# Two bilinear graph spreads on one core: row gathers replaced by weight blocks of a 128x128 node grid

### Which function is being tuned?

```python
def _spmm(edge_val, edge_row, edge_col, x, n):
    gathered = edge_val[:, None] * x[edge_col]
    return jax.ops.segment_sum(gathered, edge_row, num_segments=n)
Lf = _spmm(edge_val, edge_row, edge_col, features, n)
inter_feature = Lf * features
inter_part1 = (Lf + features) @ W1 + b1
Li = _spmm(edge_val, edge_row, edge_col, inter_feature, n)
inter_part2 = Li @ W2 + b2
return inter_part1 + inter_part2
```

### What was edited?

Before the sort, the edges are surveyed: the kernel finds where each destination window begins in the edge list, and whether the list is in order. For each of the 49 destination windows it loads a run of 4608 edges and ranks the edges in each cell of (destination window, source window). A matmul of one-hots puts each edge's code and weight at a slot of its cell: 128 slots, with one spare cell a window for the overflow of the diagonal. The grid is unpacked into four tables and stored. If all edges fit, a branch at the top of the program takes the layers with the grid, otherwise the layers of before; both are compiled.

In the layers with the grid each spread goes over 49 source windows with 50 cells each, in groups of five. VectorE makes the one-hot of the source, GpSimd the one-hot of the destination times the weight, TensorE multiplies the two into a 128x128 weight block in PSUM, ScalarE copies five blocks to SBUF, and TensorE multiplies each with the destination window's nodes and sums in PSUM. The first spread also counts relations by a matmul of eight columns per cell. The blocks are built anew in the second spread. The node tables for these gathers are no longer stored. The sort by source stays, for the last layer.

```diff
...
+def survey_edges(nc, k, grid, src, dst, etype, ew):
...
+        @block.vector
+        def _(v):
+            c = Chain(v, chain)
...
+            c.step(nc.vector.tensor_copy(node[:], raw["dst"][:]))
+            c.step(nc.vector.tensor_scalar(below[:], bound[:], node[:, 0:1], None, ALU.is_gt))
+            v.sem_inc(compared, 1)
+            c.step(nc.vector.tensor_tensor(tmp[:, 0:COLS_REAL - 1], node[:, 0:COLS_REAL - 1], node[:, 1:COLS_REAL],
+                                           ALU.is_gt))
+            c.step(nc.vector.tensor_reduce(falls[:, 0:1], tmp[:, 0:COLS_REAL - 1], AX, ALU.add))

...
+            c.did(nc.vector.tensor_scalar(nat[:, :, 1], node[:], 1.0, None, ALU.add))
+            c.step(nc.vector.tensor_copy(nat[:, :, 2], weight[:]))
...
+def fill_grid(nc, k, grid):
...
+        @block.sync
+        def _(sp):
+            for i in range(REAL_WIN):
+                if i % 7 == 0:
+                    sp.reg_load(regs, grid.first[0:1, i:i + 7])
+                first = sp.snap(regs[i % 7], min_val=0, max_val=EDGES - SPAN)
+                if i >= 2:
+                    sp.wait_ge(loaded, i - 1)
+                    sp.wait_ge(ranked, i - 1)
+                sp.dma_start(edge[:, i % 2].rearrange("p c w -> p (c w)"),
+                             grid.natural[bass.ds(first, SPAN), :].rearrange("(p c) w -> p (c w)", p=P)
+                             ).then_inc(came[i % 2], 16)
+            sp.wait_ge(came[0], 16 * ((REAL_WIN + 1) // 2))
+            sp.wait_ge(came[1], 16 * (REAL_WIN // 2))
+        @block.gpsimd
+        def _(pool):
...
+            for i in range(REAL_WIN):
+                b = i % 2
+                pool.wait_ge(ranked, i + 1)
+                if i >= 2:
+                    pool.wait_ge(moved, i - 1)
+                for q in range(WORDS):
+                    last = nc.gpsimd.tensor_tensor(cargo[:, b, :, q, :], at_cell[:, b],
+                                                   edge[:, b, :, 1 + q:2 + q].broadcast_to([P, RUN, CELLS]), ALU.mult)
+                last.then_inc(loaded, 1)
+        @block.tensor
+        def _(pe):
+            def prefix(i):
+                pe.wait_ge(counted, i + 1)
+                if i >= 2:
+                    pe.wait_ge(kept, i - 1)
+                nc.tensor.matmul(ps_base[:, i % 2, 0:REAL_WIN], k.before[:], total[:, i % 2], start=True, stop=True)
+                nc.tensor.matmul(ps_sum[0:1, i % 2, 0:REAL_WIN], k.ones[:, 0:1], total[:, i % 2],
+                                 start=True, stop=True).then_inc(based, 1)
+            prefix(0)
+            for i in range(REAL_WIN):
+                b = i % 2
+                if i + 1 < REAL_WIN:
+                    prefix(i + 1)
+                pe.wait_ge(loaded, i + 1)
+                for c in range(RUN):
+                    last = nc.tensor.matmul(ps_grid[:, b, 0:WORDS * CELLS], at_rank[:, b, c, :],
+                                            cargo[:, b, c].rearrange("p w s -> p (w s)"),
+                                            start=c == 0, stop=c == RUN - 1)
+                last.then_inc(moved, 1)
+        @block.scalar
+        def _(act):
+            for i in range(REAL_WIN):
+                b = i % 2
+                act.wait_ge(based, i + 1)
+                nc.scalar.copy(sizes[:, i, :], ps_sum[0:1, b, 0:REAL_WIN])
+                act.wait_ge(moved, i + 1)
+                nc.scalar.copy(grid.raw[:, i].rearrange("p w s -> p (w s)"), ps_grid[:, b, 0:WORDS * CELLS]
+                               ).then_inc(kept, 1)
+        @block.vector
+        def _(v):
+            c = Chain(v, chain)
+            c.step(nc.vector.memset(cum[:], 0.0))
+            def count(i):
+                b = i % 2
+                v.wait_ge(came[b], 16 * (i // 2 + 1))
+                c.step(nc.vector.tensor_scalar(key[:, b], edge[:, b, :, 0], -float(P * i), None, ALU.add))
+                c.step(nc.vector.tensor_tensor(mine[:, b], key[:, b].unsqueeze(1).broadcast_to([P, REAL_WIN, RUN]),
+                                               k.count[:, 0:REAL_WIN].unsqueeze(2).broadcast_to([P, REAL_WIN, RUN]),
+                                               ALU.is_equal))
+                hits = mine[:, b].rearrange("p s c -> p (s c)")
+                c.step(nc.vector.tensor_tensor_scan(cum[:, b, 1:1 + REAL_WIN * RUN], hits, hits, 0.0,
+                                                    ALU.add, ALU.max))
+                ends = cum[:, b].rearrange("p (s c) -> p s c", c=RUN)[:, :, 0]
+                c.step(nc.vector.tensor_sub(total[:, b], ends[:, 1:CELLS], ends[:, 0:REAL_WIN]))
+                v.sem_inc(counted, 1)
+            count(0)
+            for i in range(REAL_WIN):
+                b = i % 2
+                if i + 1 < REAL_WIN:
+                    count(i + 1)
+                v.wait_ge(based, i + 1)
+                ends = cum[:, b].rearrange("p (s c) -> p s c", c=RUN)[:, :, 0]
+                c.step(nc.vector.tensor_sub(base[:], ps_base[:, b, 0:REAL_WIN], ends[:, 0:REAL_WIN]))
+                c.step(nc.vector.tensor_tensor(place[:], cum[:, b, 1:1 + REAL_WIN * RUN].rearrange(
+                    "p (s c) -> p s c", c=RUN), base[:].unsqueeze(2).broadcast_to([P, REAL_WIN, RUN]), ALU.add))
+                c.step(nc.vector.tensor_mul(place[:], place[:], mine[:, b]))
+                c.step(nc.vector.tensor_reduce(rank[:], place[:].rearrange("p s c -> p c s"), AX, ALU.add))
+                c.step(nc.vector.tensor_scalar(over[:], rank[:], float(P), None, ALU.is_gt))
+                c.step(nc.vector.scalar_tensor_tensor(rank[:], over[:], -float(P), rank[:], ALU.mult, ALU.add))
+                c.step(nc.vector.scalar_tensor_tensor(cell[:], key[:, b], -float(SPARE), over[:], ALU.add, ALU.mult))
+                c.step(nc.vector.tensor_sub(cell[:], key[:, b], cell[:]))
+                if i >= 2:
+                    v.wait_ge(moved, i - 1)
+                c.did(nc.vector.tensor_tensor(at_rank[:, b], rank[:].unsqueeze(2).broadcast_to([P, RUN, P]),
+                                              k.count1[:].unsqueeze(1).broadcast_to([P, RUN, P]), ALU.is_equal))
+                c.step(nc.vector.tensor_tensor(at_cell[:, b], cell[:].unsqueeze(2).broadcast_to([P, RUN, CELLS]),
+                                               k.count[:, 0:CELLS].unsqueeze(1).broadcast_to([P, RUN, CELLS]),
+                                               ALU.is_equal))
+                v.sem_inc(ranked, 1)
+            v.wait_ge(kept, REAL_WIN)
+            v.wait_ge(cleared, 2)
+            c.step(nc.vector.tensor_tensor(sizes[:], sizes[:], room[:], ALU.is_gt))
+            c.step(nc.vector.tensor_reduce(grid.bad[:, 1:2], sizes[:].rearrange("p a b -> p (a b)"), AX, ALU.add))
+            c.step(nc.vector.tensor_add(grid.bad[:, 0:1], grid.bad[:, 0:1], grid.bad[:, 1:2]))
+            c.step(nc.vector.tensor_scalar(k.in_order[:], grid.bad[:, 0:1], 0.0, None, ALU.is_equal))
+def unpack_grid(nc, k, grid):
...
+        @block.vector
+        def _(v):
+            c = Chain(v, chain)
+            def turned(to, of):
+                c.did(nc.vector.tensor_copy(to[:, :, 0:REAL_WIN], of[:, :, 0:REAL_WIN].rearrange("p d s -> p s d")))
+                c.step(nc.vector.tensor_copy(to[:, :, SPARE], of[:, :, SPARE]))
+            turned(named[3], grid.raw[:, :, 0, :])
+            turned(named[2], grid.raw[:, :, 1, :])
+            c.step(nc.vector.tensor_scalar(code[:], named[3][:], -1.0, None, ALU.add))
+            c.step(nc.vector.tensor_scalar(empty[:], named[3][:], 0.0, NOWHERE, ALU.is_equal, ALU.mult))
+            for n, shift in ((0, 0), (1, 7)):
+                if shift:
+                    c.step(nc.vector.tensor_scalar(part[:], code[:], shift, P - 1, ALU.arith_shift_right,
+                                                   ALU.bitwise_and))
+                else:
+                    c.step(nc.vector.tensor_scalar(part[:], code[:], P - 1, None, ALU.bitwise_and))
+                c.step(nc.vector.tensor_tensor(named[n][:], part[:], empty[:], ALU.add))
+            c.step(nc.vector.tensor_scalar(part[:], code[:], 14, None, ALU.arith_shift_right))
+            c.step(nc.vector.tensor_copy(named[3][:], part[:]))
+            v.sem_inc(made, 1)
+        @block.sync
+        def _(sp):
+            sp.wait_ge(made, 1)
+            for n in range(4):
+                sp.dma_start(grid.by_src[n], named[n][:].rearrange("p a b -> p (a b)")).then_inc(wrote, 16)
+            sp.wait_ge(wrote, 64)
+def sort_grid(nc, k, grid, src, dst, etype, ew):
+    with ExitStack() as ctx:
+        m = Mem(nc, ctx, "grid")
+        grid.raw = m.sb("raw", [P, REAL_WIN, WORDS, CELLS])
+        grid.first = m.sb("first", [1, CELLS], I32)
+        grid.bad = m.sb("bad", [1, 2])
+        survey_edges(nc, k, grid, src, dst, etype, ew)
+        fill_grid(nc, k, grid)
+        unpack_grid(nc, k, grid)
+TG = 5
+TGS = CELLS // TG
+HELD = 5
+def each_window(eng, body):
+    body(0, 0)
+    with eng.Fori(0, (REAL_WIN - 1) // 2) as i:
```

(266 more changed lines are left out.)

366 lines of the change are left out of this document (231 added, 135 removed).

### What does the profiler show before the change?

The page is one execution under the profiler, slowest core; times in us unless marked ns, Lnnn a source line. Parts: engine busy times, 40 slices in busy tenths (PEclk is TensorE's granted clock), DMA queues, the critical chain, the costliest instruction groups (busy, mean ns, idle before and its releaser), DMA issues. The chain is left out here.

```text
span 18112.8 us, 235947 instructions
## 1 busy us (share of the span) xinstructions
PE 10014.8 (55%) x53012; PEld 7226.8 (40%) x53013; DVE 9923.6 (55%) x25599; ACT 1418.9 (8%) x2786; POOL 12541.0 (69%) x13073
## 2 busy tenths in 40 slices
PE   0199998771899997632333333333344444555554
PEld 0044444661344446622333323333344444355554
DVE  5877777882677778844333333333455555444444
ACT  0010011220101102210000000000000000111110
POOL 0377777776677777775777767777477777277776
PEclk9999999996555558975665555555666666655555
DMA  0233333330333333311111131111433332222123
GB/s 24 32 108 110 108 108 101 107 107 23 98 110 108 108 102 107 106 49 52 52 51 52 51 50 52 52 52 52 48 70 70 70 70 70 75 50 50 50 50 47
DMA packets 1013494, 1290.78 MB, mean 71 GB/s; under 512 B 529464, under 2 KB 732428, under 8 KB 1013270
## 3 DMA queue, kind: packets, MB, share of 16 engines
q0 software_dynamic: 391808, 692.60, 17.2%
q1 hardware_dynamic: 577814, 595.84, 11.0%
q10 hardware_dynamic: 43776, 1.26, 0.1%
HBM read 993.61 MB, written 289.76 MB: 71 GB/s over the span
## 5 line engine op out<-in xcount | busy, mean ns | idle before, releaser
L1083 POOL DMA_INDIRECT spread_rows<-nodes,spread_slot_index x3456 | 3380.9, 978 | 1259.3 <-issue 1051.1
L818 POOL DMA_INDIRECT maxima_rows<-gat_rows,maxima_slot_index x3456 | 3262.4, 944 | 1297.3 <-issue 963.2
L1165 PE MATMUL spread_ps_sum<-spread_msg,spread_hot 128*128 128x136 f32 (+1 forms) x6912 | 1654.2, 433 | 3249.1 <-DVE spread_msg L1294 1769.1
L1165 PEld LDWEIGHTS spread_ps_sum<-spread_msg,spread_hot 128*128 128x128 f32 x6912 | 1538.6, 330 | 3364.6 <-issue 3364.6
L1083 POOL DMA_INDIRECT mean_rows<-nodes,mean_slot_index x1728 | 1913.8, 1108 | 702.0 <-issue 526.2
L890 DVE TENSOR_REDUCE maxima_tile_best<-maxima_ps_z 128x4 f32<-128x512 f32 x3456 | 2352.8, 681 | 10.3 <-PE maxima_ps_z L871 9.6
L1083 POOL DMA_INDIRECT relate_rows<-nodes,relate_slot_index x1728 | 1766.3, 1022 | 848.0 <-issue 525.6
L584 POOL DMA_INDIRECT rec_s<-attend_scatter_out,attend_scatter_where x1616 | 1814.2, 1123 | 711.2 <-issue 390.0
L868 PE MATMUL maxima_ps_z<-top_ident,maxima_hide 128*128 128x512 bf16 x3456 | 2085.0, 603 | 182.9 <-issue 154.6
L871 PE MATMUL maxima_ps_z<-maxima_scores,top_pick 12*128 12x128 bf16 x13824 | 2081.6, 302 | 0.0
L1199 DVE TENSOR_TENSOR spread_hot<-top_count,top_sorted_s 128x1024 f32<-128x1024 f32 x432 | 529.3, 1226 | 2756.5 <-DMA spread_rows<-nodes,spread_slot_index 2753.3
(11 more groups left out here) (251 smaller groups left out, 12092.8 us busy)
## 6 DMA issues: line engine op xcount, KB each, us to landing
gat_edges<-maxima_rows SPq DMA_DIRECT2D x432, 528.0 KB, 2.8
attend_rows<-gat_edges SPq DMA_DIRECT2D x432, 528.0 KB, 3.5
maxima_rows<-gat_rows,maxima_slot_index POOLq DMA_INDIRECT x3456
spread_rows<-nodes,spread_slot_index POOLq DMA_INDIRECT x3456
mean_attrs<-in_edge_attr SPq DMA_DIRECT2D x864, 64.0 KB
mean_rows<-nodes,mean_slot_index POOLq DMA_INDIRECT x1728
relate_rows<-nodes,relate_slot_index POOLq DMA_INDIRECT x1728
rec_s<-attend_scatter_out,attend_scatter_where POOLq DMA_INDIRECT x1616
```

The source lines that it names most:

```text
L818: nc.gpsimd.indirect_dma_start(rows[:, s, t, :], None, k.gat_rows, At(slot_index[:, s, t:t + 1], 0)).then_inc(gathered[s], 16)
L1083: nc.gpsimd.indirect_dma_start(rows[:, s, t, :], None, table, At(slot_index[:, s, t:t + 1], 0)).then_inc(gathered[s], 16)
L1165: last = nc.tensor.matmul(sums(b, t // 2), hot[:, s, t, :], msg[:, b, t, :], start=t % 2 == 0, stop=t % 2 == 1)
```

### What were the times without the change?

| what | value |
|---|---|
| median of 3 runs | 18087.93 us (18083.71 to 18128.47) |
| span of the profiled execution, first to last instruction | 18112.8 us |
| busy share: TensorE, VectorE, ScalarE, GpSimd | 55%, 55%, 8%, 69% |
| mean granted TensorE clock, share of full speed | 0.689 |
| VectorE idle at the start until the edge arrays have landed | 127.8 us |
| DMA | 1013494 packets, 1290.78 MB, mean 71 GB/s |

### What was expected?

GpSimd's gathers were taken to bound the two spreads; removing them (4640 us) and two table stores (60) from 18088 us and adding 1080 fill, 260 edge and grid handling and 3030 passes gave 17760 us. Predicted 17750 us, between 17200 and 18700.

### Did it help?

The kernel now needs 9.5% more time.

The changed kernel took 19811.81 us (median of 4 runs, 19790.83 to 19825.54) against 18085.82 us for the kernel before, a ratio of 1.0947 with a 95% interval of 1.0931 to 1.0963. It is slower by 1726 us, and it lies near the time that the prediction gave for the other side.

The account below looks back on a forecast made before the run.

Parts of the forecast that it names:

- the other side: Whole kernel: TensorE waits for GpSimd or PSUM copies, clock near 0.57, passes about 5000 us, time near 19700 us; slower 0.19.
- The sum of 17760 us: Whole kernel: 18088 - 4640 - 60 (two node tables no longer stored) + 1080 + 260 + 3030 us.
- the forecast 3030 us: Both passes over the grid: 1660 us for the first, which counts relations too, and 1370 us for the second.
- GpSimd's gathers of node rows set the pace of the spreads, and the change removes them.: Two spreads before the change: 3456 gathers, 978 ns each and 364 ns until the next, together 4640 us, are removed.
- GpSimd's one-hot costs about what its 285 ns select costs, so it stays below TensorE.: Passes over the grid: GpSimd's one-hot per cell, priced by its 285 ns select, stays below TensorE's time.
- TensorE needs 0.26 us a matmul and its clock rises.: Passes: TensorE, nearly always busy, bounds them with a pair of f32 matmuls per cell at 0.26 us; 2.8 us a group.
- The fill takes 1080 us.: Filling the grid: VectorE needs 22 us for each of 49 windows, 1080 us; GpSimd's products and TensorE's matmuls fit beneath.
- Surveying the edges, unpacking the grid and reloading it take 260 us.: New stages around the fill: reading the edges once more, unpacking and reloading the grid, estimated at 260 us.

### Why was the prediction wrong?

The main cause: the grid costs 1805 us to build, and the two spreads, which were to pay for it, won only 127 us, because GpSimd's one-hots took nearly as long as the gathers they replaced. With the destination one-hot and two small copies made by VectorE, and nothing else changed, the kernel took 18122 us in place of 19812, the same as before the change (ratio 1.0011, 0.9995 to 1.0028). In the profiles the bilinear layer alone became 1629 us shorter, so nearly all of the 1726 us lost hang on the engine of that one operation.

The sum of 17760 us missed by 2052 us: 1360 are the two passes over the grid, 440 the filling of the grid, 130 time wrongly put down to the gathers, and the rest is small. The one-hots alone do not explain why the forecast gain did not come. Had the passes taken the forecast 3030 us, the time would have been near 18450 us, an estimate (19812 - 1360), and still above the 18086 us of before; only the 2774 us that they took with the one-hots on VectorE made it a draw.

- *GpSimd's gathers of node rows set the pace of the spreads, and the change removes them.* Right. The stretch from the norm ahead of the bilinear layer to its dense part took 4573 us with the gathers. I had taken 4700 us away, since I put idle time of GpSimd ahead of the spreads to their account; that is 130 us too much.
- *GpSimd's one-hot costs about what its 285 ns select costs, so it stays below TensorE.* This is the step that failed. The operation took 882 ns on average, and GpSimd, which makes five in a group of 4.3 to 4.7 us, was busy 97% and 99% of the passes. The select was an operation of another kind on the same tile; it was no price for a comparison and a product with two scalars per partition. Two instructions of 64 columns took 572 ns each against 792 for one of 128 (medians), so by a straight line between them, an estimate, 352 ns are paid by instruction and 3.4 ns by column; without the second scalar and its product it took 597 ns. VectorE did the same operation in 343 ns.
- *TensorE needs 0.26 us a matmul and its clock rises.* The clock rose as forecast: 0.92 and 0.96 in the passes, 0.57 before. With the one-hots on VectorE, TensorE was busy 99% at 0.99 and a group took 3.39 us with the count of relations and 2.27 us without, 2774 us for both passes against 3030 forecast. The mechanism was right where nothing stood in front of it; with GpSimd in front the passes took 4387 us, 1360 more than forecast.
- *The fill takes 1080 us.* VectorE's work did: it was busy 1060 us. The fill took 1518, because VectorE also waited 8.7 us in most windows for edges whose load was issued only when GpSimd had freed the buffer. I had let GpSimd's two products fit beneath VectorE's work; they took 6.4 us a window in which VectorE stood still. A third buffer of edges removed the wait, but the fill became only 116 us shorter, where 420 were expected, for VectorE's next operations then ran beside GpSimd's products and took 3.25 and 4.97 us in place of 0.18 and 2.00.
- *Surveying the edges, unpacking the grid and reloading it take 260 us.* The first two took 252 and 42 us, and the two loads came on top, some 14 us each.
- *The way to the other side: TensorE is kept waiting by GpSimd, its clock stays near 0.57, 19700 us.* The outcome was within 0.6% of that time and the first half of the reason was the real one, but the clock had no part in it. That the number is so near is luck: the passes took 4387 us, not 5000, and the fill and the smaller items made up the difference. I had given slower 0.19.

The range reached 18700 us. It was built around TensorE's clock, while the price of the one GpSimd operation, taken from a single instruction of another kind, had no range at all: 4900 of them at 882 ns take 4320 us in place of 3030, and with that the sum alone, 19050 us, lands outside.

The Trainium skill says on its page "GPSIMD Engine Reference", section 4.1 Engine selection, that elementwise work belongs on VectorE, and calls one-input operations on GpSimd "roughly line-rate". The first agrees with this case: 343 ns on VectorE, 882 on GpSimd. The second does not: at 128 columns the operation took 2.3 times as long by its median, 792 ns, and 2.6 times by its mean.

### What carries over to other kernels?

An operation that is moved to another engine has to be priced there by the same operation with the same operands and width; when the trace has none, its price needs a range of its own, and the sum should be tried at its upper end. Where a new structure has a build cost, take first what its use saves at best (here 1756 us, from 4573 to 2817 us, with TensorE busy 99% of both passes) and hold that against the build (1805 us): even so the change was a draw. And a stage's length is the work of its busiest engine only if the buffers that feed that engine are freed by something that runs ahead of it; here a third buffer took that wait away and won only 2.4 us of 30.4 a window, since VectorE's operations took longer beside GpSimd's.

### What was not expected of the hardware?

GpSimd's scalar operations on small tiles cost much beside VectorE's, and halving the columns did not halve the price: 572 ns for 128x64 elements and 792 for 128x128 with two scalars, 597 for 128x128 with one. VectorE took 343 ns for 128x128 with two.

GpSimd and VectorE hold each other up, though not always. In the fill with three buffers a VectorE operation of 0.18 us took 3.25 us beside a GpSimd product, and one of 2.00 us took 4.97. The other way round, in the changed kernel's second pass a two-input operation of VectorE ran from 13403.64 to 13404.46 us. The GpSimd one-hot that had begun before it took its usual 0.79 us:

```profile
13403.25 0.79 POOL L1024 TENSOR_SCALAR spread_hot_d<-top_count,spread_now 128x128 f32<-128x128 f32 x1
```

The one that began while it ran took longer:

```profile
13404.02 1.10 POOL L1024 TENSOR_SCALAR spread_hot_d<-top_count,spread_now 128x128 f32<-128x128 f32 x1
```

VectorE's operation itself lost nothing by the one-hot already under way: it took 0.82 us, as it did when GpSimd had no part in the passes (ns: least, median, greatest):

```profile
L1046 DVE TENSOR_TENSOR spread_hot_s<-spread_of,top_count x980: 814/820/828, 10030.0 to 12817.8; 128x640 f32<-128x640 f32 x196
```

One-hots stretched in this way raise their mean from the usual 792 ns to 882, about 0.45 us a group of five. That is a tenth of the group, and the main cause stands without it: five at 0.79 us would still take 3.96 us, more than the 3.39 and 2.27 us that TensorE took for a group once VectorE made the one-hots.

The page "SBUF — State Buffer" of the Trainium skill, section "SBUF: two separate sides", says that the two engines share a pair of ports by an exclusive lock which one instruction holds to its end. The rows of the fill agree with it. Those of the spread agree only in part, since the one-hot that had begun first did not hold VectorE back.
